# Projecting values ahead of scores, a second bank for the second feed-forward half, and a mask from two 64-row tiles

**Profile.** One profiled execution on the slowest core, in us unless ns is written; L12 is line 12 of the kernel. 1 busy time (PEld: TensorE's weight loads), 2 busy tenths in 40 slices (PEclk: granted clock), 3 DMA queues, 4 the chain that ended last, 5 costly groups with the idle time before them and its releaser, 6 DMA issues. The chain is left out here.

```text
span 4595.0 us, 167423 instructions
## 1 busy us (share of the span) xinstructions
PE 4112.4 (89%) x70858; PEld 3335.7 (73%) x71050; DVE 3218.4 (70%) x5446; ACT 2632.4 (57%) x4318; POOL 2429.1 (53%) x1973
## 2 busy tenths in 40 slices
PE   6886999999999999999999999999998759668767
PEld 6885777777777777777777777777776449558457
DVE  4557777877778777877778777777775564564554
ACT  2324666666665666566666666666665437546445
POOL 3335665666566556656666566655663227517026
PEclk9997999999999999999999999999999869878878
DMA  1003222232222222232222222222221021221122
GB/s 27 0 0 92 68 68 69 58 90 69 69 66 78 69 68 67 61 85 71 67 70 77 71 67 68 70 62 70 68 66 44 10 64 49 72 63 44 28 67 77
DMA packets 214267, 281.83 MB, mean 61 GB/s; under 512 B 58926, under 2 KB 103764, under 8 KB 212788
## 3 DMA queue, kind: packets, MB, share of 16 engines
q1 hardware_dynamic: 199796, 249.82, 20.6%
q0 software_dynamic: 9536, 19.55, 1.6%
q10 hardware_dynamic: 4224, 2.10, 0.2%
HBM read 54.95 MB, written 18.28 MB: 16 GB/s over the span
## 5 line engine op out<-in xcount | busy, mean ns | idle before, releaser
L1717 POOL TENSOR_TENSOR local_normed<-local_rot,local_sines 128x512 f32<-128x512 f32 x768 | 954.8, 1279 | 837.4 <-PE local_bank L1429 832.9
L1727 POOL TENSOR_TENSOR local_normed<-local_normed,local_inv_norm 128x1024 f32<-128x1024 f32 x384 | 734.2, 1934 | 273.8 <-ACT local_inv_norm L1617 273.8
L1794 DVE TENSOR_TENSOR local_rot<-local_bank,local_table 128x1024 f32<-128x1024 f32 x384 | 470.2, 1224 | 399.9 <-ACT local_squares L1598 393.3
L1347 PE MATMUL local_bank<-local_wqkv_hi,local_ys_hi 128*128 128x512 f32 x1152 | 493.5, 428 | 33.9 <-issue 22.0
L1593 ACT COPY local_v_tile<-local_bank 128x1024 f32<-128x1024 f32 x192 | 195.1, 1016 | 545.0 <-PE local_bank L1349 545.0
L1794 DVE TENSOR_TENSOR local_sines<-local_bank,local_table 128x1024 f32<-128x1024 f32 x384 | 466.1, 1214 | 0.0
L1800 DVE TENSOR_REDUCE local_norm<-local_squares 128x16 f32<-128x1024 f32 x384 | 463.8, 1208 | 0.0
L1349 PE MATMUL local_bank<-local_wqkv_hi,local_ys_lo 128*128 128x512 f32 x1152 | 456.8, 397 | 0.0
L1348 PE MATMUL local_bank<-local_wqkv_lo,local_ys_hi 128*128 128x512 f32 x1152 | 454.7, 395 | 0.0
L1598 ACT ACTIVATE local_squares<-local_bank 128x1024 f32<-128x1024 f32 x384 | 397.0, 1034 | 76.9 <-PE local_bank L1349 76.9
L1781 DVE TENSOR_REDUCE local_top<-local_bank 128x16 f32<-128x1024 f32 x192 | 234.8, 1223 | 239.3 <-PE local_bank L1377 238.8
(11 more groups left out here) (406 smaller groups left out, 8821.5 us busy)
## 6 DMA issues: line engine op xcount, KB each, us to landing
local_vals<-local_v_tile SPq DMA_DIRECT2D x1152, 130.0 KB
local_vals<-local_v_tile SPq DMA_DIRECT2D x672, 65.0 KB
local_stage<-in_L_ffn_Wqkv SPq DMA_DIRECT2D x6, 1536.0 KB, 7.7
moe_w<-in_L_ffn_W SPq DMA_DIRECT2D x3, 2048.0 KB, 9.7
x_rows<-moe_rows SPq DMA_DIRECT2D x24, 256.0 KB, 4.6
moe_w<-y_rows SPq DMA_DIRECT2D x24, 256.0 KB, 5.3
local_wo<-in_L_ffn_Wo SPq DMA_DIRECT2D x6, 512.0 KB
moe_taken<-x_rows,moe_take POOLq DMA_INDIRECT x149, 2.6
```

The lines of the kernel that those rows point to most:

```text
L1347: nc.tensor.matmul(out, hi, wqkv_hi[:, d0:d1], start=True, stop=False)
L1717: last = nc.gpsimd.tensor_tensor(of_heads(normed, a)[:, :, to], of_heads(rot, a)[:, :, to], of_heads(sines, a)[:, :, of], ALU.add)
L1727: nc.gpsimd.tensor_tensor(of_heads(normed, a), of_heads(normed, a), inv_norm[:, a * HEADS:(a + 1) * HEADS].unsqueeze(2).to_broadcast([P, H ...
L1794: last = nc.vector.tensor_tensor(of_heads(out, a), src, table[:, m % TILES, row, :].unsqueeze(1).to_broadcast([P, HEADS, HD]), ALU.mult)
```

**Timings so far.**

| what | value |
|---|---|
| time, median of 3 runs (lowest to highest) | 4583.93 us (4583.06 to 4589.22) |
| time of the profiled execution / its span | 4596.79 us / 4595.0 us |
| PE busy over the span | 4112.4 us, 89% |
| PEld (weight loads) busy | 3335.7 us, 73% |
| DVE busy | 3218.4 us, 70% |
| ACT busy | 2632.4 us, 57% |
| POOL busy | 2429.1 us, 53% |
| mean granted TensorE clock over the span | 0.948 |
| first and last mask matmul | at 397.4 us and 3515.4 us |

**Reference program.**

```python
for i in range(6):
    x = attn_layer(shift_tokens(x), Wqkv[i], q_scale[i], k_scale[i], Wo[i]) + x
    x = ffn_layer(shift_tokens(x), ln_g[i], ln_b[i], W1[i], b1[i], W2[i], b2[i]) + x

def attn_layer(x, Wqkv, qs, ksc, Wo):
    q, k, v = jnp.split(x @ Wqkv, 3, -1)           # 128 -> 3 x 1024, then split in 16 heads
    q, k = l2norm(q) * qs, l2norm(k) * ksc
    q = q * cos * scale + rotate_half(q) * sin * scale
    k = k * cos / scale + rotate_half(k) * sin / scale
    return local_attention(q, k, v) @ Wo

def local_attention(q, k, v):
    # windows of 32 queries see their own 32 keys and the 32 before
    mask = (it < jb) | (it > jb + 32) | (jb == -1)
    sim = jnp.einsum('bhwie,bhwje->bhwij', bq, bk2) * 8.0
    sim = jnp.where(mask, -jnp.finfo(sim.dtype).max, sim)
    return jnp.einsum('bhwij,bhwje->bhwie', jax.nn.softmax(sim, -1), bv2)

def ffn_layer(x, g, bln, W1, b1, W2, b2):
    xn = (x - mu) / jnp.sqrt(var + 1e-05) * g + bln
    a, gate = jnp.split(xn @ W1 + b1, 2, -1)       # 341 each
    return a * jax.nn.gelu(gate, approximate=False) @ W2 + b2
```

**Change tried.** Four edits, all in the local transformer:

1. In iterations with t = 3 that are not the last of a layer (7 of 8 sequences, 42 in all), TensorE projects the values of tile k+1 before it makes the scores of tile k. Elsewhere the order stays.
2. The second half of the feed-forward output, made at t = 2, goes to bank 7. The first half, and both halves where they are made at t = 1, stay in bank 3. Waits on readers of these banks follow.
3. The mask's two matmuls contract over 64 rows instead of 128, the first on array rows 0 to 63, the second on rows 64 to 127. The identity becomes a 0/1 table that maps the 64 rows to the 128 queries.
4. VectorE adds the output projection to the residual (`add_output`) before the second half of the sums of squares, not after it.

```diff
...
     SCORES, VALUES, PROBS, OUT_TURN = (0, 1), (2, 3), (0, 1), (2, 3)
     QK, QK_TURN = ((4, 5), (6, 7)), ((2, 3), (4, 5))
     WEIGHED, WO_BANK = ((0, 1), (4, 5)), 2
-    FFN_TURN, FFN_BACK, FFN_HIDDEN, FFN_OUT = (6, 7), 6, (6, 7, 3), 3
+    FFN_TURN, FFN_BACK, FFN_HIDDEN, FFN_OUT = (6, 7), 6, (6, 7, 3), {1: 3, 2: 7}
 
     def body(ph):
         sb = ph.sb
...
         def is_seq(n):
             return 0 <= n < RUNS
 
+        def values_first(k):
+
+            return k % TILES == 3 and (k + 1) % PER_LAYER
+
         def out_halves(n, t):
 
             if n % SEQS == SEQS - 1:
...
             def _(sp):
                 sp.dma_start(base[:], w["rotary"]).then_inc(consts_loaded, 16)
                 sp.dma_start(band[:], w["band"]).then_inc(consts_loaded, 16)
+                sp.dma_start(band_rows[:], w["band_rows"]).then_inc(consts_loaded, 16)
                 for i, key in enumerate(("q_scale", "k_scale")):
                     sp.dma_start(scales[:, i].rearrange("p l d -> p (l d)"), w[key].rearrange("l d -> (l d)").partition_broadcast(P)).then_inc(consts_loaded, 16)
 
...
                                           2: [("y_tok_ready", n - 1, (6, 7))], 3: [("gelu_done", n - 1, (6, 7, 3))]}[t]:
                         if is_seq(m) and set(parts) & set(banks):
                             pe.wait_ge(q[key], seq(key, m))
-                    if is_seq(n - 2) and out_halves(n - 2, t) and 3 in banks:
+                    if is_seq(n - 2) and out_halves(n - 2, t) and FFN_OUT[t] in banks:
                         pe.wait_ge(q["seq_done"], seq("seq_done", n - 2, out_halves(n - 2, t)[-1] + 1))
 
                 def make_scores(m):
...
                     pe.wait_ge(q["att_ready"], tile("att_ready", m - 1, 1))
                     t = m % TILES
                     for odd in range(2):
-                        nc.tensor.matmul(bank[:, SCORES[odd], :], ident16[:], band8[:, min(t, 1)].rearrange("p h k -> p (h k)"),
-                                         start=True, stop=False, skip_group_check=True)
+                        half = slice(HD * odd, HD * odd + HD)
+                        nc.tensor.matmul(bank[:, SCORES[odd], :], band_rows16[half], band8[half, min(t, 1)].rearrange("p h k -> p (h k)"),
+                                         start=True, stop=False, skip_group_check=True, tile_position=(HD * odd, 0))
                     for c in range(CH):
                         for b in range(BLOCKS):
                             for odd in range(2):
...
                         pe.wait_ge(q["gelu_done"], seq("gelu_done", n, i + 1))
                         nc.tensor.matmul(bank[0:hn, FFN_HIDDEN[i], :], w1[:, h0:h0 + hn], xn[:], start=True, stop=True).then_inc(q["a_done"], 1)
 
-                def ffn_out(n, half):
+                def ffn_out(n, half, k):
                     pe.wait_ge(q["prod_ready"], seq("prod_ready", n))
-                    if half and n % SEQS < SEQS - 1:
-                        pe.wait_ge(q["seq_done"], seq("seq_done", n, half))
+                    t = k % TILES
+                    if t == 2:
+                        after_qk(k)
+                        pe.wait_ge(q["y_tok_ready"], seq("y_tok_ready", n + 1))
                     cols = slice(half * 256, half * 256 + 256)
                     for i, (h0, hn) in enumerate(HCH):
-                        last = nc.tensor.matmul(bank[:, FFN_OUT, cols], w2[0:hn, i, :], gates[0:hn, i, cols], start=(i == 0), stop=(i == 2))
+                        last = nc.tensor.matmul(bank[:, FFN_OUT[t], cols], w2[0:hn, i, :], gates[0:hn, i, cols], start=(i == 0), stop=(i == 2))
                     last.then_inc(q["w2_done"], 1)
 
                 for k in range(-2, ALL + 8):
                     n, t = k // TILES, k % TILES
+                    if values_first(k) and is_tile(k + 1):
+                        project_v(k + 1, k)
                     if is_tile(k):
                         make_scores(k)
                     if t == 3 and is_seq(n - 1):
                         ffn_back(n - 1, k)
-                    if is_tile(k + 1):
+                    if not values_first(k) and is_tile(k + 1):
                         project_v(k + 1, k)
                     if is_tile(k + 2):
                         project_qk(k + 2, 0, k)
...
                         ffn_a(n - 2, k, (1, 2))
                     if is_seq(n - 2):
                         for half in out_halves(n - 2, t):
-                            ffn_out(n - 2, half)
+                            ffn_out(n - 2, half, k)
                     if t == 1 and is_seq(n - 1):
                         ffn_turn(n - 1, k)
                     if t == 3 and is_seq(n - 1):
...
                 nc.vector.memset(table_pick[:], 0.0)
                 credit(dve, DVE_MADE)
                 dve.wait_ge(consts_loaded, CONST_LOADS)
-                nc.vector.tensor_copy(ident16[:], g.ident[:])
+                nc.vector.tensor_copy(band_rows16[:], band_rows[:])
                 nc.vector.tensor_copy(band8[:], band[:].unsqueeze(2).to_broadcast([P, 2, CH, WIN])).then_inc(pads_ready, 1)
 
                 def scale_tables(layer):
...
                         nc.vector.scalar_tensor_tensor(gates[0:hn, i, :], bank[0:hn, FFN_HIDDEN[i], :], b1[0:hn, i:i + 1], gates[0:hn, i, :],
                                                        ALU.add, ALU.mult).then_inc(q["prod_ready"], 1)
 
-                def ffn_add(n, half, made):
+                def ffn_add(n, half, made, t):
                     s, cols = n % SEQS, slice(half * 256, half * 256 + 256)
                     dve.wait_ge(q["w2_done"], seq("w2_done", n, made + 1))
-                    nc.vector.scalar_tensor_tensor(g.XH[:, s, cols], bank[:, FFN_OUT, cols], ln[:, 2:3], g.XH[:, s, cols], ALU.add, ALU.add).then_inc(q["seq_done"], 1)
+                    nc.vector.scalar_tensor_tensor(g.XH[:, s, cols], bank[:, FFN_OUT[t], cols], ln[:, 2:3], g.XH[:, s, cols], ALU.add, ALU.add).then_inc(q["seq_done"], 1)
 
                 scale_tables(0)
                 for part in range(3):
...
                         ffn_shift(n - 1)
                     if is_tile(k):
                         divide(k, 0)
+                    if is_tile(k - 1):
+                        add_output(k - 1)
                     if is_tile(k + 2):
                         sum_squares(k + 2, 1)
-                    if is_tile(k - 1):
-                        add_output(k - 1)
                     if is_tile(k):
                         divide(k, 1)
                     if t == 0 and is_seq(n - 2):
                         ffn_products(n - 2)
                     if is_seq(n - 2):
                         for half in out_halves(n - 2, t):
-                            ffn_add(n - 2, half, out_halves(n - 2, t)[-1])
+                            ffn_add(n - 2, half, out_halves(n - 2, t)[-1], t)
                     if t == 1 and is_seq(n - 1):
                         ffn_stats(n - 1)
                     if is_tile(k + 3) and (k + 3) % PER_LAYER == 0 and k > 0:
...
     c["rotary"] = rotary.reshape(TILES, P, 4, 64).transpose(1, 0, 2, 3)
     r, k = np.arange(P)[:, None], np.arange(64)[None]
     near = (k >= r % 32) & (k <= r % 32 + 32)
-    c["band"] = np.stack([np.where(near & ((r >= 32) | (k >= 32)), 0, NEVER), np.where(near, 0, NEVER)], 1).astype(f)
+    c["band"] = np.stack([np.where(near & ((r % 64 >= 32) | (k >= 32)), 0, NEVER), np.where(near, 0, NEVER)], 1).astype(f)
+    c["band_rows"] = np.where(r % 64 < 32, r % 64 == i, (i >= 32) & (r % 32 == i % 32)).astype(f)
 
 
     angle = np.arange(TOKENS, dtype=f)[:, None] * (f(10000) ** (-(np.arange(32) / 32)).astype(f))[None]
...
```

More of the change, by code:

```diff
@@ L1180, in body @@
         band8 = sb("band8", [P, 2, CH, WIN], BF16)
-        ident16 = sb("ident16", [P, P], BF16)
+        band_rows = sb("band_rows", [P, P])
+        band_rows16 = sb("band_rows16", [P, P], BF16)
         squares = sb("squares", [P, 2 * INNER])
@@ L1225, in body @@
         masks_ready, tables_ready, pads_ready = ph.sem("masks_ready"), ph.sem("tables_ready"), ph.sem("pads_ready")
-        CONST_LOADS, FFN_LOADS = 16 * 4, 16 * 11
+        CONST_LOADS, FFN_LOADS = 16 * 5, 16 * 11
         PE_MADE = ("scores_done", "v_projected", "qk_projected", "probs_turned", "qk_turned", "out_turned", "pv_done", "wo_done",
@@ L2370, in build_program @@
         local_transformer_phase(nc, g, "local", of("L0_ffn", "Wqkv", "q_scale", "k_scale", "Wo", "ln_g", "ln_b", "W1", "b1", "W2", "b2")
-                                | {n: a[n] for n in ("rotary", "band")})
+                                | {n: a[n] for n in ("rotary", "band", "band_rows")})
         add_back_phase(nc, g, "back")
```

**After the run.** Change in run time: -1.0%.

The changed kernel took 4543.95 us (median of 4 runs, 4533.95 to 4548.55) against 4583.58 us for the kernel before: a ratio of 0.9897, 95% interval 0.9880 to 0.9914. Two later comparisons, on two chips, gave 4544.41 against 4592.26 us, ratio 0.9901 (0.9886 to 0.9917), and 4554.23 against 4602.06 us, ratio 0.9898 (0.9882 to 0.9913). One part in a hundred is 46 us.

The account below looks back on a forecast made before the run. The prediction took TensorE to bound the local transformer. Half-row mask 35 us plus early values 8 us made 43 us off 4584 us, so 4541 us, range 4527 to 4573 us.

Parts of the forecast that it names:

- TensorE bounds the stage: Local transformer: TensorE busy 482.67 of 500 us, every other engine at most 386 us, so time off its queue comes off the end.
- The half-row masks run side by side: Mask matmuls ahead of the scores: full overlap takes 0.22 us off each of 192 tiles, 42 us; late start 0.18 us, 35 us.
- Early values save 0.2 us of ScalarE's delay: Values copied during the scores: probabilities' turn no longer waits behind ScalarE's normalisation and squares, 0.2 us in 42 iterations, 8 us.
- The vector order avoids a 0.3 us wait: VectorE's residual add would hold the early projection by some 0.3 us; the new order removes that before it arises.
- The other bank only permits: Second bank for feed-forward output: only permits the early projection; no new wait expected from scores coming 1.4 us later.
- The ways to slower: Strongest: mask tiles do not overlap, switching costs 19 us, later scores 8 us: 4611 us; slower by over 0.2%: chance 0.04.
- tiles that run one after the other: Half-row mask tiles without overlap: only 8 us gained, 4576 us; in the slower case each pays 0.1 us of switching, 19 us.
- late exponentials: Scores come 1.4 us later behind early values; no new wait expected, but in the slower case 0.2 us in 42 iterations, 8 us.

**Why the prediction was right in its sum and wrong in its terms.**

The main cause of the gain, and of more than half of it: with the next tile's values projected ahead of the scores of every fourth tile, TensorE stands still less while it waits for its own instructions. These stops are seen as pauses, gaps of over 0.15 us inside a run of small matmuls in which the program has no wait; the kernel before has 61 us of them. Everything of the change but the half-row mask gave 34 us (ratio 0.9926, interval 0.9905 to 0.9946). In that kernel the pauses fell to 37 us in all, and inside the scores of that tile, which has t = 3, from 22.8 us in 25 to 6.2 us in 10. That is some 24 of the 34 us, and a shorter delay of ScalarE, told below, is 7. With all of the change but the early values the ratio was 0.9955, with them 0.990: they are 25 us of it.

- **TensorE bounds the stage, so that what leaves its queue leaves the time.** Right in the main. The busy share was 97% at full clock, and the time fell. But its busy time hid the 61 us of pauses, because the ends of matmuls are modelled and rows are merged. A part of what left the queue came back there: with the half-row mask alone the pauses grew to 75 us.
- **The half-row masks run side by side, 0.18 to 0.22 us off each of 192 tiles, 35 us in the sum.** The overlap is real: both masks take the time of one, and from the first mask to the first score it is 0.32 us instead of 0.53 us. The term was mis-sized: with the mask changed alone the kernel took 0.34% less (interval 0.21 to 0.47%), 15 us. Two things were left out. The first is what stands ahead of the mask. A 128-row mask's weight load ran under the last feed-forward matmul; the 64-row one begins behind it, and that gives 0.1 us back. From the last feed-forward weight load to the first score 1.38 us became 1.27 us. At t = 2, where the work ahead is on 64 rows already, 0.32 us were gained instead. Together the scores came 31 us sooner, not far from the forecast. The second and larger one is the pauses: they took about half of the 31 us back.
- The Trainium skill, page "TensorEngine Tiling (Array Packing)", section "Key Properties", says that a change of tiling mode drains TensorE. By that rule the new mask moves the change from 128 to 64 rows from behind the mask to ahead of it, and at t = 2 takes two changes away. The trace agrees: the idle time of the weight loads ahead of the mask is 0.79 us now, and the gain is 0.32 us at t = 2 beside 0.11 us elsewhere. The drain itself is in no row.
- **Early values save 0.2 us of ScalarE's delay in 42 iterations, 8 us.** This part was there. In iterations with t = 3 that have no pause there, from the first score to the first transpose of the probabilities it took 7.10 us before. It takes 5.56 us now, and with the 1.38 us of the projection that was moved away 6.94 us: 0.16 us less, 7 us in all. What was missed is the larger effect of the same move: the kernel with everything but the mask gained 34 us, not 8. The pauses stood in the trace as idle time by "issue" ahead of scores, 25 us, and the prediction gave them no term.
- **The vector order avoids a 0.3 us wait.** Right in kind, low in size: with the old order put back the way to the scores of t = 3 grew by 0.44 us in the median, the pauses inside them from 5.6 to 16.5 us, and the kernel lost about 23 us of its 46 (ratio 0.9952).
- **The other bank only permits.** Nothing speaks against it: mask, bank and vector order without the early values measured 0.9955 (0.9940 to 0.9971), the mask alone 0.9966 (0.9953 to 0.9979). Bank and order were not taken apart there.
- **The ways to slower** (tiles that run one after the other, late exponentials) did not come. Both masks overlap, and in the iteration looked at the late scores have their maximum subtracted at 1600.84 us, 0.4 us before ScalarE takes up their exponentials.

That the forecast of 4541 us met the measured 4544 us is luck, made of two errors: 35 us forecast for the mask where 15 were measured, and 8 us for the early values where 34 were.

What stays open: that the pauses are a late supply of instructions rests on four things. They begin at one place modulo 256 records. A packet of 16,384 bytes on q8 lands 1.2 to 1.6 us ahead of their end. A feed-forward output computed twice ahead of the scores of t = 3 cost 24 us for 54 us of work and took their pauses from 22.8 to 4.7 us. With the feed-forward output moved ahead of the weighed values of t = 2, the pauses inside those went from 10.0 to 1.0 us. More instructions without more work would have been the direct test; the empty instructions put in for it were not in the program that ran. The packets of the late blocks began later than others (2.0 us after TensorE's start on the block ahead, beside 1.15 us). Why they did, and why a wait ahead of the early values raised the pauses behind it, is not settled.

**What to carry to other kernels.**

In an unrolled kernel bound by TensorE, look inside the long runs of small tiled matmuls for gaps without a releaser (61 us here), and put long matmuls with few instructions between the dense runs: 1.4 us of projections ahead of a run of 256 instructions were worth 25 us here without taking any work away. Before expecting the gain of smaller array tiles, count from the last instruction of the work ahead, since a weight load that no longer runs under it can cost half of what the overlap gives (0.1 of 0.21 us here, in three of four tiles). Where two edits share a stage, measure each alone: a sum that comes out right says little about its terms.

**What the runs showed of the hardware.**

- TensorE's instructions come in packets of 16,384 bytes, one for every 256 records (500 and 500 between 412 and 3450 us). In the median a packet begins 1.15 us after TensorE's start on the block ahead and takes 1.0 us. A pause ends 1.2 to 1.6 us after it has landed, 1.4 us in the median. That is some 3.5 us in all. Of the pauses over 0.4 us in all traces the median was 0.7 us, the longest 2.5 us.
- Between two 64-row tiles the overlap is complete: two bf16 matmuls of 512 columns into two banks took 0.39 us together, one of 128 rows 0.38 us.
- What a half-row matmul gains hangs on its neighbour: 0.32 us from the work ahead to the first score where that work was on 64 rows already, 0.11 us where it was on 128.
- Work can be had for less than its length: 54 us of doubled matmuls ahead of the scores cost 24 us (17 to 30).
